# Cross-attention loop: a longer pipeline with the scores of two heads in one block

### What does this kernel compute?

```python
x = layer_norm(x, ln_m_g, ln_m_b)           # context, 8 x 120 x 256
lat = layer_norm(latents, ln_l_g, ln_l_b)   # 8 x 256 x 256
q = lat @ Wq
kv_input = jnp.concatenate([x, lat], axis=1)
kv = kv_input @ Wkv
k, v = jnp.split(kv, 2, axis=-1)
...
dots = jnp.einsum('bhid,bhjd->bhij', q, k) * scale
attn = jax.nn.softmax(dots, axis=-1)
out = jnp.einsum('bhij,bhjd->bhid', attn, v)
out = out.transpose(0, 2, 1, 3).reshape(b, m, heads * dim_head)
return out @ Wout
```

### What does the change do?

A step now computes both query chunks' scores first, each chunk with the products of its two heads in turn, in four PSUM banks. The maximum takes two heads in one instruction, and so does GpSimd's multiplication. Six transposes stand in one block, and VectorE, not ScalarE, copies them out. The product of probabilities and values lags two steps and takes a bank of the projections. The output projection of a batch is done at once, for all its pairs, in the next batch's second step. The k projection comes before that of q.

```diff
-        probs = sb("probs", [P, TPP, KC * P], fp32, attn)
+        probs = sb("probs", [P, 2, TPP, KC * P], fp32, attn)
...
-        oT = sb("oT", [P, 2, NQ], fp32r, attn)
+        oT = sb("oT", [P, PAIRS, 2, NQ], fp32r, attn)
...
-        PROJ, SCORE, TRANS, ACC, HEADS = banks[0:2], banks[2:4], banks[4:6], banks[6], banks[7]
+        SCORE = [psum[:, 2 * c:2 * c + 2, 0:NKV] for c in range(QC)]
+        TRANS = psum[:, 4:6, :].rearrange("p a n -> p (a n)")[:, 0:2 * KC * P]
+        PROJ = banks[6:8]
...
-        ITEMS = [[(1, "q"), (3, "k")] for _ in range(PAIRS)]
+        ITEMS = [[(0, "av"), (1, "k"), (2, "q")] for _ in range(PAIRS)]
+        ITEMS[0] += [(3, ("v", 0, 1)), (3, ("v", 0, 2))]
+        ITEMS[1] += [(3, ("o", c)) for c in range(QC)]
         for c in range(KC):
-            ITEMS[1 + c] += [(3, ("v", 1, c))]
+            ITEMS[2 + c] += [(3, ("v", 1, c))]
...
 GpSimd
+                    for c in range(QC):
+                        pool.wait_ge(rinv_done, QC * s + c + 1)
+                        both_heads = probs[:, q % 2, 2 * c:2 * c + 2, 0:NKV]
+                        nc.gpsimd.tensor_tensor(both_heads, both_heads,
+                                                rinv[:, q % 2, 2 * c:2 * c + 2].unsqueeze(2).broadcast_to([P, 2, NKV]),
                                                 ALU.mult).then_inc(probs_ready, 1)
...
 ScalarE
+            def exponentials(s, c, par):
+                act.wait_ge(max_done, QC * s + c + 1)
+                wait(act, trans_done, QC * (s - 2) + c + 1)
+                for h in range(2):
+                    j = 2 * c + h
+                    nc.scalar.activation(probs[:, par, j, 0:NKV], SCORE[c][:, h, :], ACT.Exp,
+                                         bias=negmax[:, par, j:j + 1],
+                                         accum_out=rowsum[:, par, j:j + 1]).then_inc(exp_done, 1)
...
+                if stage_on(b, q, 0):
+                    exponentials(s, 0, q % 2)
+                for item in items[0]:
+                    heads_hi(b, q - 2, item)
+                if stage_on(b, q, 0):
+                    exponentials(s, 1, q % 2)
+                for item in items[1]:
+                    proj_hi(*item, (q + 1) % 2)
...
 VectorE
+            def maxima(s, c, par):
+                dve.wait_ge(scores_done, 2 * (QC * s + c + 1))
+                nc.vector.tensor_reduce(negmax[:, par, 2 * c:2 * c + 2], SCORE[c], AX, ALU.max,
+                                        negate=True).then_inc(max_done, 1)
...
+            def transposed(s, c):
+                dve.wait_ge(trans_done, QC * s + c + 1)
+                wait(dve, av_done, 2 * s)
+                nc.vector.tensor_copy(probsT[:, :, :, c * P:(c + 1) * P].rearrange("p h k n -> p (h k) n"),
+                                      TRANS.rearrange("p (a n) -> p a n", n=P)).then_inc(pT_ready, 1)
...
+                if stage_on(b, q, 0):
+                    for c in range(QC):
+                        maxima(s, c, q % 2)
+                between(0)
+                if stage_on(b, q, 1):
+                    transposed(s - 1, 0)
+                if stage_on(b, q, 0):
+                    reciprocal_sums(s, 0, q % 2)
+                for item in items[0]:
+                    heads_lo(b, q - 2, item)
                 if stage_on(b, q, 0):
                     reciprocal_sums(s, 1, q % 2)
+                for item in items[1]:
+                    evacuate(*item, s + 1, (q + 1) % 2)
+                between(1)
+                for item in items[2]:
+                    evacuate(*item, s + 1, (q + 1) % 2)
+                between(2)
                 if stage_on(b, q, 1):
+                    transposed(s - 1, 1)
+                for item in items[3]:
+                    evacuate(*item, s + 1, (q + 1) % 2)
...
 TensorE
+            def scores(b, q, c):
                 s = b * PAIRS + q
+                par = q % 2
+                if c == 0:
                     pe.wait_ge(qk_ready, 2 * (s + 1))
+                wait(pe, exp_done, 2 * (QC * (s - 1) + c + 1))
+                for n, (a, a2) in enumerate(((0, 0), (0, 1), (1, 0))):
+                    for h in range(2):
+                        rows = slice(h * DH, (h + 1) * DH)
+                        ins = T.matmul(SCORE[c][:, h, :], qT[rows, par, a, c * P:(c + 1) * P], kT[rows, par, a2, :],
+                                       start=n == 0, stop=n == 2)
+                        if n == 2:
+                            ins.then_inc(scores_done, 1)
...
+            def transpose_probs(b, q, c):
                 s = b * PAIRS + q
+                pe.wait_ge(probs_ready, QC * s + c + 1)
+                wait(pe, pT_ready, QC * s + c)
+                for h in range(2):
+                    for k in range(KC):
+                        at = (h * KC + k) * P
+                        ins = T.transpose(TRANS[:, at:at + P], probs[:, q % 2, 2 * c + h, k * P:(k + 1) * P],
+                                          ident[:, :])
                 ins.then_inc(trans_done, 1)
...
+            def output_projection(dst, c, bb, pairs):
+                pe.wait_ge(wo_ready, 1)
+                for p in pairs:
+                    pe.wait_ge(oT_ready, PAIRS * bb + p + 1)
+                    ins = split_product(dst[:, 0:D], lambda a: oT[:, p, a, c * P:(c + 1) * P],
+                                        lambda a: wo_s[:, a, p, :], p == 0, p == PAIRS - 1, skip_group_check=True)
+                return ins
...
+                if now:
+                    for c in range(QC):
+                        scores(b, q, c)
+                for item in items[0]:
+                    v_times_probs(b, q - 2, item, lefts.pop(0))
...
+                if prev:
+                    transpose_probs(b, q - 1, 0)
+                for item in items[1]:
+                    project(*item, (q + 1) % PAIRS, lefts.pop(0))
...
+                for item in items[2]:
+                    project(*item, (q + 1) % PAIRS, lefts.pop(0))
...
+                if prev:
+                    transpose_probs(b, q - 1, 1)
+                for item in items[3]:
+                    project(*item, (q + 1) % PAIRS, lefts.pop(0))
```

More of the change, by code:

```diff
@@ L182, in cross_attention_then_routed_ffn @@
         y_row = sb("y_row", [P, 2, 1], u32)
-        banks = [stack.enter_context(nc.psum_tensor(f"bank{n}", [P, 512], fp32)) for n in range(8)]
-        PROJ, SCORE, TRANS, ACC, HEADS = banks[0:2], banks[2:4], banks[4:6], banks[6], banks[7]
+        psum = stack.enter_context(nc.psum_tensor("psum", [P, 8, 512], fp32))
+        banks = [psum[:, n, :] for n in range(8)]
+        SCORE = [psum[:, 2 * c:2 * c + 2, 0:NKV] for c in range(QC)]
+        TRANS = psum[:, 4:6, :].rearrange("p a n -> p (a n)")[:, 0:2 * KC * P]
+        PROJ = banks[6:8]
         def wait(eng, s, value):
@@ L210, in cross_attention_then_routed_ffn @@
-        OFFSET = [sum(len(i) for i in ITEMS[:q]) for q in range(PAIRS + 1)]
+            ITEMS[2 + c] += [(3, ("v", 1, c))]
+        ITEMS[6] += [(3, ("x", 0, d)) for d in range(DC)]
+        ITEMS[7] = [(0, "av"), (2, "k"), (2, "q"), (3, ("v", 0, 0))]
         AHEAD = DC + 3
-        assert OFFSET[PAIRS] % 2 == 0
-        ROUTING = {3: {0: ("g", 0), 1: ("l", 0), 2: ("g", 1), 3: ("l", 1)},
[4 rows of a table removed]
-        ROUTE_AT = {(5, 0): (0, (0, 1)), (5, 1): (0, (2, 3)), (5, 2): (0, (4, 5)), (5, 3): (0, (6, 7)),
[1 row of a table removed]
+        DONE = len([item for item in sum(ITEMS, []) if item[1] != "av"])
@@ L224, in cross_attention_then_routed_ffn, with numbered @@
+        STEADY = AHEAD - QC
+        assert len(sum(ITEMS, [])) % 2 == 0
+        ROUTING = {3: {1: [("g", 0)], 2: [("l", 0)], 3: [("g", 1)]},
[4 rows of a table added]
+        ROUTE_AT = {(5, 1): (0, (0, 1)), (5, 2): (0, (2, 3)), (5, 3): (0, (4, 5)), (6, 0): (0, (6, 7)),
[1 row of a table added]
                     (7, 0): (1, (0, 1)), (7, 1): (1, (2, 3)), (7, 2): (1, (4, 5)), (7, 3): (1, (6, 7)),
                     (8, 0): (1, (8, 9)), (8, 1): (1, (10, 11)), (8, 2): (1, (12, 13, 14)), (8, 3): (1, (15, 16, 17))}
+        PLACES = 4
+        def numbered(first, wanted, b, batch_of):
+            n, turn = first
+            found = [[] for _ in range(PLACES)]
+            for place, what in wanted:
+                found[place].append((b * DONE + n, turn % 2, what, batch_of(what)))
+                n, turn = n + (what != "av"), turn + 1
+            return found, (n, turn)
@@ L227, in final_items @@
         def final_items(last_q):
-            n, found = (B - 1) * OFFSET[PAIRS] + AHEAD + OFFSET[3], [[]] * 5
+            start = sum(ITEMS[:3], [])
+            after = (STEADY + len(start) - 3, len(start) + STEADY)
             for q in range(3, last_q + 1):
[L231 to L236, removed]
@@ L237, in final_items @@
-            return found, n
+                wanted = []
+                for at in range(PLACES):
+                    own = [what for place, what in (ITEMS[q] if q < PAIRS - 1 else ITEMS[0][0:1] if q < PAIRS + 2 else [])
```

(142 more changed lines are left out.)

75 lines of the change are left out of this document (34 added, 41 removed), and 10 rows, old and new, of tables (ROUTE_AT, ROUTING).

### What does the profiler show before the change?

One profiled execution on the slowest core, in us unless ns is written; L12 is line 12 of the kernel. 1 busy time (PEld: TensorE's weight loads), 2 busy tenths in 40 slices (PEclk: granted clock), 3 DMA queues, 4 the chain that ended last, 5 costly groups with the idle time before them and its releaser, 6 DMA issues.

```text
span 1127.9 us, 22892 instructions
## 1 busy us (share of the span) xinstructions
PE 1038.1 (92%) x6240; PEld 817.8 (73%) x6241; DVE 467.1 (41%) x1250; ACT 532.4 (47%) x1282; POOL 489.4 (43%) x615
## 2 busy tenths in 40 slices
PE   3999999999999999999999971599899999999994
PEld 2777777777777777777777741488788888888883
DVE  5344444443443443444434655133333333333331
ACT  4666666666666666666675540222122212222221
POOL 5356665665665665656655477011111111111111
PEclk9999999999999999999999965799999999999998
DMA  5515364535634544554545548746557558282113
GB/s 186 160 58 168 134 202 137 172 137 167 220 115 156 179 142 141 167 164 149 186 147 162 167 160 291 245 104 193 164 164 233 147 141 236 43 239 40 28 24 89
DMA packets 82627, 173.67 MB, mean 154 GB/s; under 512 B 6984, under 2 KB 52104, under 8 KB 82568
## 3 DMA queue, kind: packets, MB, share of 16 engines
q1 hardware_dynamic: 68152, 157.51, 43.1%
q0 software_dynamic: 7296, 9.47, 4.8%
q10 hardware_dynamic: 7152, 6.35, 2.1%
HBM read 92.26 MB, written 83.15 MB: 156 GB/s over the span
## 4 chain that ended last, share of the span: by engine, by line
PE 82%; DMA 7%; DVE 3%; issue 3%; ACT 2%; POOL 1%; DVEq 0%; SPq 0%; POOLq 0%; ACTq 0%
PE bank L196 60%; PE bank L1187 10%; PE bank L1201 7%; DMA W<-split_weights 7%; PE bank L1289 3%; DVE xin L838 1%; POOL slot_rows L530 1%; DVE negmax L949 1%; PE bank L1267 1%; DMA stage<-in_L_xattn_Wkv 1%; ACT probs L674 1%; PE bank L1135 0%; ACT kvT L616 0%; DMA split_weights<-stage 0%; POOL probs L543 0%
## 5 line engine op out<-in xcount | busy, mean ns | idle before, releaser
L543 POOL TENSOR_TENSOR probs<-probs,rinv 128x376 f32<-128x376 f32 x256 | 202.7, 813 | 181.3 <-DVE rinv L940 181.3
L196 PE MATMUL bank<-W,xgT 128*128 x960 | 238.4, 405 | 10.8 <-issue 8.8
L196 PEld LDWEIGHTS bank<-W,xgT 128*128 128x128 f32 x960 | 180.9, 192 | 53.5 <-issue 12.4
L599 POOL DMA_INDIRECT x_scratch<-y_sb,y_row x40 | 62.3, 1558 | 350.4 <-DVE y_sb L1086 350.4
L196 PE MATMUL bank<-kT,qT 64*128 64x376 f32 x768 | 199.8, 366 | 2.5 <-ACT probs L674 2.5
L667 ACT ACTIVATE probsT<-bank 128x384 f32<-128x384 f32 x256 | 125.2, 489 | 84.9 <-PE bank L1187 73.0
L196 PEld LDWEIGHTS bank<-kT,qT 64*128 64x128 f32 x768 | 119.7, 185 | 57.5 <-issue 43.0
L949 DVE TENSOR_REDUCE negmax<-bank 128x1 f32<-128x376 f32 x256 | 138.0, 542 | 53.5 <-PE bank L196 52.4
L674 ACT ACTIVATE probs<-bank,negmax 128x376 f32<-128x376 f32 x256 | 146.3, 571 | 9.1 <-DVE negmax L949 8.7
L1187 PE MATMUL bank<-ident,probs 128*128 128x128 f32 x768 | 141.6, 294 | 3.6 <-POOL probs L543 3.6
L448 POOL TENSOR_TENSOR stage<-stage 128x1024 fp32r<-128x1024 f32 x46 | 109.7, 2384 | 56.3 <-ACT stage L650 55.8
(11 more groups left out here) (147 smaller groups left out, 1159.0 us busy)
## 6 DMA issues: line engine op xcount, KB each, us to landing
split_weights<-stage SPq DMA_DIRECT2D x48, 1024.0 KB, 4.9
W<-split_weights SPq DMA_DIRECT2D x96, 512.0 KB, 4.7
stage<-in_L_ffn_w SPq DMA_DIRECT2D x48, 512.0 KB, 5.9
slot_rows<-filler SPq DMA_DIRECT2D x8, 2193.0 KB, 10.0
xg<-slot_rows ACTq DMA_DIRECT2D x40, 129.0 KB, 4.2
xin<-in_x SPq DMA_DIRECT2D x8, 256.0 KB, 3.5
stage<-in_L_xattn_Wkv SPq DMA_DIRECT2D x2, 1024.0 KB, 9.2
x<-in_x SPq DMA_DIRECT2D x8, 256.0 KB, 2.8
```

What stands on the lines that cost most here:

```text
L196: ins = nc.tensor.matmul(outp, stationary(a), moving(b), start=first and n == 0, stop=last and n == 2, **kw)
L543: nc.gpsimd.tensor_tensor(probs[:, j, 0:NKV], probs[:, j, 0:NKV], rinv[:, q % 2, j:j + 1].broadcast_to([P, NKV]), ALU.mult).then_inc(probs ...
L599: nc.gpsimd.indirect_dma_start(out=sum_dram, out_offset=bass.IndirectOffsetOnAxis(ap=y_row[:, par, :], axis=0), in_=y_sb[:, par, :], in_of ...
```

### How fast was the old version?

| what | before |
|---|---|
| time, median of 3 runs | 1128.03 us (1124.16 to 1131.86) |
| profiled execution, its own time | 1129.68 us |
| its span in the trace | 1127.9 us |
| busy TensorE / VectorE / ScalarE / GpSimd | 1038.1 / 467.1 / 532.4 / 489.4 us |
| busy TensorE in 290 to 490 us | 199.33 of 200 us |
| granted TensorE clock there | 1.00 |
| granted TensorE clock in 640 to 670 us | 0.77 |

### What happened to the run time?

Change in run time: -6.4%.

The changed kernel takes 1054.86 us, the median of four runs (1052.4 to 1063.79), where the kernel before took 1128.85 us beside it. The ratio is 0.9362, with a 95% interval from 0.9296 to 0.9429: 74 us less.

What follows compares the result with a forecast made beforehand. TensorE was taken to bound the attention loop; it would gain about 1.7 us a step, 109 us over 64 steps, of which 1.0 us a step, 64 us, was kept, giving 1066 us, range 1032 to 1100 us.

Steps and rivals of the forecast that it cites:

- TensorE bounds the loop: Attention loop of the kernel before: TensorE sets the time, at 8.63 us a step without a value projection.
- Scores fall from 2.84 to 1.4 us a step: Score products on TensorE: two heads' products run at the same time, six pairs at 0.237 us, 1.4 us for 2.84 us.
- Twelve transposes in two blocks save 0.3 us: Transposes on TensorE: two blocks instead of four save perhaps 0.3 us of 1.92 us a step.
- TensorE gains 1.7 us a step, of which 1.0 us stays: TensorE over 64 steps: about 1.7 us a step gained, 109 us; 1.0 us a step kept, 64 us.
- a new ring: Scores, maximum, four exponentials, ScalarE's k and q copies, VectorE's low parts, next scores: 6.8 us beside TensorE's 6.9 us.
- The strongest way to the other side: VectorE's transposes' copies delay maxima and low parts; ring about 9.1 us, kernel 1160 us; slower by over 1%: chance 0.09.

### Why was the prediction right, and the step of it that failed?

The main cause of the 74 us is that score products of two heads run at the same time, each in its half of the array's 128 rows. With all score products put on one half (the first head's computed twice, the second's left out) and nothing else changed, the kernel took 1114.09 us in place of 1054.86 us, and the twelve products of a step 2.27 us in place of 1.23 us: 59 us of the 74. The pairing put into the kernel before, with half the score blocks but without the rest of the change, brought that kernel from 1129.62 to 1070.39 us. The Trainium skill, page "TensorE: Matmul & The Clock Gate", section "Part 3: Packing small matmuls — row/col tiling", says that small matrix products placed on different tiles of the array run concurrently in it; the trace agrees, with two products begun at once and a block of 1.23 us against 2.27 us.

- *TensorE bounds the loop.* Right for the kernel before, where it was busy 199.33 of 200 us in mid-loop. In the changed kernel it is busy 187.19 of 200 us and waits in nearly every step, but what was added to its work still came out in the time nearly in full: 1.04 us more of scores a step cost 0.93 us a step.
- *Scores fall from 2.84 to 1.4 us a step.* Right in kind, a little short in size: 1.23 us in the chain. The forecast charged the whole fall to the pairing. The run on one half splits it: the pairing is 2.27 - 1.23 = 1.04 us, and 2.84 - 2.27 = 0.57 us came without it. Three products of one head, 0.71 us, six of two heads, 0.71 us, and twelve, 1.23 us, fit 0.173 us a couple and 0.19 us a block; three blocks fewer are 0.57 us. This split is worked out from the block times, and was not tried by itself; the starts of the products, in the last section, agree with it.
- *Twelve transposes in two blocks save 0.3 us.* Right in kind; measured 1.92 - 1.48 = 0.44 us.
- *TensorE gains 1.7 us a step, of which 1.0 us stays.* Score and transposes together gained 1.61 + 0.44 = 2.05 us, and 1.17 us a step stayed. 64 us was forecast, 74 us came: gain and loss were both set too low, and mostly offset each other, so that the total came so near is in part luck.
- *The loss comes from a new ring: exponentials, ScalarE's copies of k and q, VectorE's low parts, next scores; 6.8 us in a plain step, one without value or output projections.* This step failed. A plain step did take 6.98 us (score starts at 340.86 and 347.84 us), but the nearness is luck, as another path set it. The four exponentials take 2.60 us (342.70 to 345.30 us) and not 3.1 us, and after them ScalarE waits for TensorE: 0.18 us for k's product, 0.90 us for q's. The wait in nearly every step was another: the product of probabilities and values now sits in a bank of the projections, q's product needs that bank, and VectorE frees it only after a transposes' copy (0.96 us) and a reciprocal that stand ahead of the low part of the heads in its program. TensorE waited 47 times in 400 us for it, 19.5 us in all. The scores waited for q's low part only six times, 2.1 us in all. With the low part of the heads moved to the front the kernel took 1032.01 us, 23 us less, and a plain step 6.48 us (score starts at 327.98 and 334.46 us). How long the ring through the exponentials would be if nothing else held it up was not tried.

The timeline of the changed kernel in that plain step shows the path: from the copy of the transposes to the bank's release, to q's product, to its copy and low part, to the next scores (start us, us, engine, line, operation, tile, shapes, count, and the idle time before with what ended it). By the program, the reciprocal at 345.33 us needs the first chunk's exponentials only, which were over at 343.92 us; it starts when VectorE is done with the copy.

```profile
343.72 0.20 ACT L688 ACTIVATION_READ_ACCUMULATOR probs<-psum,negmax 128x1 f32 x1
...
344.46 0.96 DVE L982 COPY probsT<-psum 128x768 f32<-128x768 f32 x1 [0.95 <-PE psum L1259]
...
345.08 0.22 ACT L688 ACTIVATION_READ_ACCUMULATOR probs<-psum,negmax 128x1 f32 x1
345.33 0.15 DVE L976 RECIPROCAL rinv<-rowsum 128x2 f32<-128x2 f32 x1
345.40 0.40 DVE L990 TENSOR_TENSOR oT<-psum,oT 128x256 fp32r<-128x256 f32 x1
345.48 0.48 ACT L650 ACTIVATE kT<-psum 128x376 fp32r<-128x376 f32 x1 [0.18 <-PE psum L199]
...
345.86 0.97 PE L199 MATMUL psum<-kvT,wq_s 128*128 128x256 f32 x6 [0.41 <-DVE oT L990]
...
346.86 0.38 ACT L644 ACTIVATE qT<-psum 128x256 fp32r<-128x256 f32 x1 [0.90 <-PE psum L199]
...
347.84 1.31 PE L1247 MATMUL psum<-kT,qT 64*128 64x376 f32 x12 [0.36 <-DVE qT L843]
```

- *The strongest way to the other side: VectorE's fixed order holds up the ring, 1160 us.* It did not come, but its kind is real: that order cost 23 us. How near the loss lay is shown by two more runs. With the second chunk's scores moved behind the first transposes on TensorE, still in couples, the kernel took 1144.57 us, 1.3% slower than the kernel before; with VectorE's second maximum moved along it took 1138.84 us, and the waits had passed from the heads' low part to k's. There the ring of the forecast, from a late maximum through the exponentials to ScalarE's copy of k, did hold up the step. So having both chunks' scores ahead of the other products starts maxima and exponentials early enough that the pairing's gain is kept.

### What carries over to other kernels?

Where a product uses only 64 of the array's rows, put products for the other half into the same block, as was done here in another PSUM bank: a small edit with that in it was worth 59 of the 74 us of a large rewrite. When TensorE becomes faster, look at who frees each bank it is about to write; a low part behind a copy of 0.95 us in another engine's program cost 23 us. Start the longest ring of other engines (maximum, exponential, copies) first in each step, and fill in the independent products behind it: with the second half of the scores put later the kernel lost 90 us.

### What did the runs show of the hardware?

The couples do not depend on the heads alternating in the program. With three products of one head ahead of three of the other, two products still began together at 306.43 us, and the block took 1.24 us. If products were begun strictly in order, only the last of one head and the first of the next could overlap: nine turns of 0.173 us and the fixed 0.19 us would be 1.75 us, an estimate from the block times above. The signals show a couple: of each head only the third product signals, and in that run the third products of the two heads start 0.010 us apart (median over 64 blocks; 0.003 us with the heads alternating). The records hold no place in the program, so that the products were reordered on their way to the chip is not ruled out. The section of the Trainium skill on packing small matmuls, named above, says that matrix products start strictly in program order and that weight loads are pulled ahead of products under way. If the program reached the chip in its order, the couples and the 1.24 us do not fit the first of these, and the measurement decides.

A block of products on half the rows costs some 0.19 us beside its products, by the same fit (2.27 us measured for twelve on one half, 12 x 0.173 + 0.19 = 2.27 us). The trace of the kernel before shows where it is spent (medians over the whole execution, from start to start). In a block of three the second product starts 0.277 us after the first and the third 0.171 us after the second; the transposes behind the block, which use all rows, start 0.262 us after the third. Ahead of the block it costs too: the first score product starts 0.203 us after the last transpose, where transposes follow each other at 0.109 us. Between two blocks on all rows nothing of the kind is seen: q's projection starts 0.120 us after the output projection, and its products follow each other at 0.118 us. So the cost lies at the changes between 64 rows and 128, and the changed kernel, with one score block a step and not four, has fewer of them; how much of the 15 us this made was not tried by itself. The Trainium skill, page "TensorEngine Tiling (Array Packing)", section "Tiling Modes", says that a change of the tiling mode drains the engine; these starts agree with a cost at each change.
